# Rings of eight for turned rows and bias columns, and a second PSUM bank for row transposes, in the expert blocks of an attention and mixture-of-experts kernel

**Trace summary.** How to read it: one execution, slowest core, us unless ns; L and a number is a source line. 1 busy time by engine, 2 the same in 40 slices (tenths; PEclk the granted TensorE clock), 3 DMA queues, 4 the chain that set the end, 5 groups by cost and what they waited for, 6 DMA issues and landing times.

```text
span 370.6 us, 11502 instructions
## 1 busy us (share of the span) xinstructions
PE 342.9 (93%) x4381; PEld 309.7 (84%) x4381; DVE 244.5 (66%) x774; ACT 157.3 (42%) x369; POOL 129.9 (35%) x130
## 2 busy tenths in 40 slices
PE   7997999999999999999999999999999999999920
PEld 7766999887899988789998878888889999999910
DVE  4898764679966467986646798856656544555415
ACT  4752442455344145534414553422345555555500
POOL 4022422203077320307632021535137675454530
PEclk9998999999999999999999999999999999999975
DMA  7952330333001000000100007100646677766029
GB/s 253 319 207 80 160 152 20 136 139 126 9 27 41 18 9 3 0 11 26 51 11 8 1 2 223 31 19 27 160 147 194 181 212 216 198 183 200 29 68 278
DMA packets 32774, 38.68 MB, mean 104 GB/s; under 512 B 4139, under 2 KB 25024, under 8 KB 31696
## 3 DMA queue, kind: packets, MB, share of 16 engines
q1 hardware_dynamic: 27248, 31.90, 27.7%
q0 software_dynamic: 2272, 4.46, 3.5%
q10 hardware_dynamic: 3200, 1.58, 1.4%
HBM read 22.91 MB, written 15.47 MB: 104 GB/s over the span
## 4 chain that ended last, share of the span: by engine, by line
PE 74%; DVE 12%; DMA 4%; issue 4%; POOL 2%; ACT 2%; SPq 1%; ACTq 0%; DVEq 0%; POOLq 0%
PE ps L1357 9%; PE ps L1372 8%; PE ps L1176 8%; PE ps L1128 7%; PE ps L1218 7%; PE ps L1183 7%; PE ps L1155 6%; PE ps L1060 5%; PE ps L1062 5%; PE ps L1061 5%; DVE vcs L722 2%; PE ps L1344 2%; PE ps L1208 2%; DMA zin<-zbuf 2%; DVE am L757 2%
## 5 line engine op out<-in xcount | busy, mean ns | idle before, releaser
L645 ACT ACTIVATE hT<-ps,b1t 128x128 f32<-128x128 f32 x156 | 44.5, 368 | 37.8 <-PE ps L1357 37.8
L767 DVE TENSOR_TENSOR state<-ps,state 128x260 f32<-128x260 f32 x64 | 27.4, 428 | 43.7 <-ACT os L602 41.5
L480 POOL DMA_INDIRECT ybuf<-yr,slot x32 | 31.8, 994 | 67.9 <-DVE yr L852 28.6
L602 ACT ACTIVATE os<-ps 128x260 f32<-128x260 f32 x64 | 24.8, 388 | 68.5 <-PE ps L1183 68.5
L438 POOL TENSOR_TENSOR on<-tcs,rden 128x1024 f32<-128x1024 f32 x16 | 30.4, 1901 | 66.7 <-DVE rden L780 66.7
L518 POOL DMA_INDIRECT zbuf<-z,tokens x39 | 37.9, 973 | 30.4 <-DVE z L1003 23.7
L1176 PE MATMUL ps<-vcs,am 128*64 128x65 f32 x1024 | 42.9, 227 | 0.0
L1372 PE MATMUL ps<-w_sb,hT 128*128 x312 | 41.9, 278 | 0.6 <-DVE zs L999 0.5
L1357 PE MATMUL ps<-xb,w1b 128*128 128x128 f32 x312 | 42.3, 279 | 0.0
L1128 PE MATMUL ps<-qT,kT 64*128 64x128 f32 x512 | 37.3, 285 | 3.6 <-DVE am L757 3.6
L1176 PEld LDWEIGHTS ps<-vcs,am 128*64 128x64 f32 x1024 | 37.4, 139 | 3.9 <-issue 0.2
(11 more groups left out here) (121 smaller groups left out, 565.5 us busy)
## 6 DMA issues: line engine op xcount, KB each, us to landing
w1b<-in_L_ffn_w SPq DMA_DIRECT2D x39, 256.0 KB, 2.8
ybuf<-blank SPq DMA_DIRECT2D x8, 1152.0 KB, 4.7
yb<-ybuf SPq DMA_DIRECT2D x39, 72.0 KB, 2.7
w_sb<-in_L_ffn_w SPq DMA_DIRECT2D x8, 256.0 KB, 4.3
x_sb<-in_L_attn_x SPq DMA_DIRECT2D x4, 256.0 KB, 5.7
pair<-c_pair SPq DMA_DIRECT2D x16, 64.0 KB, 2.0
zin<-zbuf SPq DMA_DIRECT2D x4, 256.0 KB, 4.9
zin<-zbuf ACTq DMA_DIRECT2D x4, 256.0 KB, 5.4
```

The costliest lines, as they stand in the source:

```text
L480: pool.indirect_dma_start(ybuf, bass.IndirectOffsetOnAxis(ap=slot[:, k, c:c + 1], axis=0), yr[:, k, c, :], None).then_inc(y_out[u], 16)
L645: act.activation(hT[:, b % 2, f, :], ps[:, b % 2 * 2 + f // 2, f % 2 * P:f % 2 * P + P], ACT.Gelu, bias=b1t[:, b % XR, f:f + 1]).then_inc( ...
```

**Timings so far.**

| | before |
|---|---|
| median of 3 runs | 373.92 us (371.94 to 565.96) |
| span of the profiled execution | 370.6 us |
| TensorE busy (matmul / weight load) | 342.9 us (93%) / 309.7 us (84%) |
| VectorE busy | 244.5 us (66%) |
| ScalarE busy | 157.3 us (42%) |
| GpSimd busy | 129.9 us (35%) |

**Task.**

```python
x = x + attention(layernorm(x))            # cosine-weighted linear attention, 16 heads of 64
xf = layernorm(x)
logits = xf @ gate_w                       # 8 experts
top_w, top_idx = top_k(logits, 2); top_w = softmax(top_w)
h = gelu(einsum('td,edf->tef', xf, w1) + b1, approximate=False)
y = einsum('tef,efd->ted', h, w2) + b2
x = x + einsum('ted,te->td', y, combine)   # combine holds top_w at top_idx, 0 elsewhere
```

**Patch.** The rings `xb` and `b1t` have eight places in place of four. The transposed rows of block b go to PSUM bank 6 for odd blocks from 13 on, and to bank 5 for all others as before. The transpose of block b waits for the copy of block b-2 from block 13 on, in place of that of block b-1. At block 13 TensorE also waits for the second table of blocks, which used bank 6.

```diff
+ROWS_TWO = 12
...
+def row_bank(b):
+
+    return 6 if b >= ROWS_TWO and b % 2 else 5
+
+
-YR, ZR, WR, XR = 10, 8, 6, 4
+YR, ZR, WR, XR = 10, 8, 6, 8
...
             def block_rows(b):
                 expert_of(b)
                 dve.wait_ge(xb_ps, b - 1)
-                dve.tensor_copy(xb[:, b % XR, :], ps[:, 5, b % 2 * P:b % 2 * P + P]).then_inc(xb_ok, 1)
+                dve.tensor_copy(xb[:, b % XR, :], ps[:, row_bank(b), b % 2 * P:b % 2 * P + P]).then_inc(xb_ok, 1)
                 tokens_of(b)
...
                     pe.wait_ge(lg_ok, NS)
+                if b == ROWS_TWO + 1:
+                    pe.wait_ge(tab_ok, 2)
                 if b >= 3:
-                    pe.wait_ge(xb_ok, b)
-                pe.transpose(ps[:, 5, b % 2 * P:b % 2 * P + P], yb[b % YR][:, 0:D], ident[:]).then_inc(xb_ps, 1)
+                    pe.wait_ge(xb_ok, b if b <= ROWS_TWO else b - 1)
+                pe.transpose(ps[:, row_bank(b), b % 2 * P:b % 2 * P + P], yb[b % YR][:, 0:D], ident[:]).then_inc(xb_ps, 1)
```

**Effect.** Faster: a run takes 0.71% less time than it did.

| | before | after |
|---|---|---|
| median of 8 executions each | 372.25 us | 369.47 us |
| ratio, 95% interval | | 0.9929 [0.9901, 0.9956] |
| span of the profiled execution | 370.6 us | 367.7 us |
| transposes of blocks 13 to 38, first to last start | 50.55 us | 48.08 us |
| one block, median distance of transposes from block 16 on | 1.988 us | 1.896 us |

A forecast was written before the change was run, and what follows sets the result against it. The prediction took TensorE to bound the kernel from about 280 to 350 us. Rings 0, banks at most 0.3 us gained, added wait 0: sum 0 to -0.3 us, forecast 373.0 us, between 370.8 and 375.6, no change (within 2%: 0.93).

The forecast's parts named there:

- The rings take away nothing: VectorE's ring wait before the bias copy: rings of four already meet it, so rings of eight take away 0 us.
- The argument by program order: VectorE before block b: the wait asks for activations of b-4, yet the weighing just finished needed those of b-3.
- The profile's name for that gap: VectorE idle 15.9 us before the bias copy, 14.9 of it named ScalarE's activation; the prediction blamed a register load instead.
- The change only lets one transpose run ahead of the wait: TensorE, two banks: can hide one transpose's slot, about 0.11 us, only where TensorE waits; at most 0.3 us gained.
- three waits, 1.0 us in all: TensorE's waits for VectorE's copy of turned rows, from the profile; even the whole 1.0 us would be 0.3%.
- busy 39.44 of 40 us: TensorE between 300 and 340 us, at full granted clock: taken to bound the kernel where the change acts.
- The copy ends 0.3 us before the next transpose: VectorE's copy of turned rows (314.18, 0.28 us) ends some 0.3 us before TensorE turns the next block's rows.
- the slower case: Moved wait between transpose and hidden product met late: TensorE restarts in 25 blocks, 6 us, 380 us; over 2% slower 0.04.
- the added wait for the table: One wait added for a table that has long been made: 0 us.
- the end of the kernel is untouched: Behind 350 us: last scatter, read back and store are not changed.

**Why the prediction was wrong.**

The prediction said no change: 373.0 us, at least 370.8, with at most 0.3 us of gain. The kernel took 369.47 us against 372.25 us, a ratio of 0.9929 [0.9901, 0.9956].

**The main cause.** In every second expert block from block 14 on, TensorE started the row transpose late, because its queue stood at the wait in front of it until VectorE's copy of the rows before had ended. In one such block, followed record by record, the wait passed 0.04 us after the copy's end; the weight load came 0.075 us later, in place of under the product before; and the next three products started 0.081, 0.028 and 0.061 us late, 0.17 us in that block. Over blocks 14 to 38 this loss was 3.12 us before and 0.66 us after, and the difference, 2.46 us, equals what the time from the transpose of block 13 to that of block 38 gained (50.55 to 48.08 us). After the change the transpose waits only for the copy before that one, and the wait for this copy is left to the hidden product behind it: this gives the copy one product's slot, 0.11 us, more, and lets the wait ride on that product's weight load, so that the queue need not stop.

The margin is thin. In both kernels the copy ends 1.94 us after the start of the last product ahead of the transpose of its rows (1.93 to 1.97 us in most blocks). To keep the next transpose in step it would have had to end by 1.78 us before the change (a block of 1.896 us and a slot of 0.112 us, less the 0.110 us by which the weight load leads, 0.075 and 0.040 us). After the change it may end at 1.96 us (the same block and slot, less the 0.053 us that a weight load came after the copy for which it had waited). These are estimates from the traces; by them only some 0.02 us is to spare, and a further VectorE copy in front of this one, which delayed it by 0.13 us, used it up.

**How it was shown.** With the second bank alone, under the old wait, the kernel took 372.02 us, ratio 0.9993 [0.9957, 1.0029]. With the second bank and the moved wait but the old rings it took 369.50 us, ratio 0.9944 [0.9904, 0.9983]. The kernel before with only VectorE's copy made earlier, old wait and old bank, took 368.15 us, ratio 0.9912 [0.9882, 0.9943], and lost 0.16 us at these three starts. The changed kernel with VectorE's copy delayed by another copy, 0.13 us, took 371.94 us, the time before; its trace places 1.3 us of the 2.5 us that came back behind block 13, and the rest is not shown to come from the delay. So it is the arrival of the copy against the wait that counts.

**The rings take away nothing: right.** Rings of eight alone took 372.87 us, ratio 1.0025 [0.9996, 1.0053], with the gap of nearly 0.5 us before VectorE's bias copy unchanged. The argument by program order held: the work that VectorE had just finished already needed what the ring's wait asks for. The profile's name for that gap, ScalarE, was wrong, as the prediction supposed: a register load of 0.31 us and register operations fill it.

**The change only lets one transpose run ahead of the wait: right in kind, wrong in size, and this is the step that failed.** The prediction took the number of waits from the idle column: three waits, 1.0 us in all, of which at most 0.3 us could be gained. TensorE was in fact delayed in 13 of 25 blocks and the change gained 2.46 us there. Nor were the three the right ones. The timeline of the kernel before shows them at blocks 7, 8 and 18; two of the three, 0.75 us, lie ahead of block 13, where the change does not act:

```profile
285.30 0.30 PE L1344 MATMUL ps<-ident,yb 128*128 128x128 f32 x1 [0.23 <-DVE xb L993]
...
288.01 0.30 PE L1344 MATMUL ps<-ident,yb 128*128 128x128 f32 x1 [0.52 <-DVE xb L993]
...
308.71 0.30 PE L1344 MATMUL ps<-ident,yb 128*128 128x128 f32 x1 [0.29 <-DVE xb L993]
```

The idle column missed nearly all late blocks because a matrix product's record lasts 0.275 us while the next starts 0.111 us after it; a start that comes 0.081 us late still lies under the record before it, and counts as no idle time. For the same reason "busy 39.44 of 40 us" was read as a full TensorE. The Trainium skill, "Perfetto Trace Analysis", section "Tensor Engine Instruction (MATMUL, LD_WEIGHTS)", says that the end of a TensorE record is an estimate from the instruction's size and not an observation; the trace fits that, with records of 0.275 us that start 0.111 us apart, and shows by itself that a record's length is not the time to the next start. The weight loads' records are shorter, 0.14 to 0.19 us, and part of the loss did show in front of them: 2.9 us of idle time ahead of the transposes' weight loads before, 0.8 us after. That row was there to be read, and the prediction left it aside.

**The copy ends 0.3 us before the next transpose: read from the wrong block.** The copy looked at did end 0.29 us before the next transpose, at 314.75 us, and the wait there passed 0.14 us before the weight load had its turn. But that block was one of those in time, and it was in time because the block before it had been delayed. The next block's copy ended at 316.582 us, 0.04 us after the moment at which the transpose's weight load should have started (316.538). A delay of one block gives the following one slack, since VectorE's work for it starts from a product issued before the delay (the 1.94 us above are the same in late blocks and in punctual ones); so late and punctual blocks alternate, and half of the blocks show nothing. The hint was there: of the two neighbouring transposes that were looked at, one had a record of 0.30 us with the first hidden product 0.13 us behind it, the other 0.27 and 0.11.

**What a wait costs.** The prediction took 0.11 us, a slot, for what one wait could give back. The 13 late blocks gave back 0.16 to 0.25 us each, since behind the late weight load the first two hidden products start late as well. The same restart cost stood in the prediction as what could make the changed kernel slower, if its moved wait were met late, 0.25 us in each of 25 blocks; in truth the kernel before was paying some of it, and the change removed most. The moved wait was met late in three blocks of 25 (17, 18 and 30), for 0.66 us in all.

**What else was off.** The forecast started from 373 us, and the kernel before, over more runs, took 372.25 us: 0.7 us of the miss. The price of the slower case, 6 us on 373.0 us, is 379 us, not the 380 us that the prediction named. That the added wait for the table costs nothing and that the end of the kernel is untouched agrees with the traces as far as one execution shows: the time behind the start of the last product was 16.7 to 17.9 us in all kernels, in no order by the change.

**What to carry to other kernels.**

Where TensorE runs a stream of small products, do not read its headroom from the busy share or the idle column; count products in a stretch and multiply by the undisturbed distance of two starts. From the transpose of block 13 to that of block 38 there are 425 products; at 0.1115 us each they need 47.4 us of the 50.55 us before the change. That leaves 3.2 us, of which the change took 2.5 us and the earlier copy 3.0 us. The busy time of the weight loads told the same: from 300 to 340 us it was 38.28 us before, 39.02 with the change and a delayed copy, 39.41 with the change and 40.00 with the earlier copy. Over all seven kernels it puts the block stretches in their order, which the busy time of the products does not. And look at two or more neighbouring iterations before you call a wait met: a wait that is met late in every second one looks met in the other.

**What the runs showed of the hardware that was not expected.**

A wait that stands as an instruction of its own in TensorE's queue cost more than its lateness: in the kernel before, from the end of VectorE's copy it took 0.040 us until the wait passed, 0.075 us more to the weight load and 0.031 us to the product, 0.146 us in all (0.146 to 0.152 us in each of the 13 late blocks). Where the wait was carried by the weight load itself, as in the late blocks of the changed kernel with and without the delayed copy, the load started 0.052 to 0.054 us after the copy's end.
